# Ones-products moved behind the states, their PSUM tile and the second output product's in another ring, and D times x summed into y first

**Trace summary.** The page is one execution under the profiler, slowest core; times in us unless marked ns, Lnnn a source line. Parts: engine busy times, 40 slices in busy tenths (PEclk is TensorE's granted clock), DMA queues, the critical chain, the costliest instruction groups (busy, mean ns, idle before and its releaser), DMA issues.

```text
span 2152.1 us, 27982 instructions
## 1 busy us (share of the span) xinstructions
PE 1901.9 (88%) x9936; PEld 1531.5 (71%) x9936; DVE 1453.8 (68%) x2124; ACT 1308.6 (61%) x2532; POOL 824.2 (38%) x632
## 2 busy tenths in 40 slices
PE   5588798989999898989898989898989888799897
PEld 4466677767777787777776777777767766677686
DVE  4477867786768677877778676868786877523212
ACT  4677657575757575767666666666766665323232
POOL 2122425243525252434433433444242523345353
PEclk9799999999999999999999999999999999999998
DMA  3325332342334232524152324332443242113342
GB/s 101 135 86 150 98 118 73 117 121 89 110 97 141 83 116 79 159 71 129 62 153 63 130 69 147 91 110 90 126 106 99 91 134 87 54 59 108 98 118 74
DMA packets 134249, 222.95 MB, mean 104 GB/s; under 512 B 11616, under 2 KB 65632, under 8 KB 125664
## 3 DMA queue, kind: packets, MB, share of 16 engines
q1 hardware_dynamic: 134112, 221.17, 34.1%
HBM read 215.88 MB, written 5.24 MB: 103 GB/s over the span
## 4 chain that ended last, share of the span: by engine, by line
PE 54%; DVE 22%; ACT 10%; issue 8%; DMA 4%; POOL 2%; SPq 0%; ACTq 0%; POOLq 0%; DVEq 0%
PE bank L1199 13%; PE bank L1201 12%; PE bank L1200 12%; PE bank L1259 5%; DVE ssum L916 4%; PE bank L1269 4%; DVE x_ch L822 3%; DMA raw<-w_stream 3%; PE bank L1253 3%; DVE x_ch L885 3%; DVE pm L867 3%; ACT pm L639 2%; PE bank L1236 2%; ACT sw_h L567 1%; DVE ytmp L876 1%
## 5 line engine op out<-in xcount | busy, mean ns | idle before, releaser
L437 POOL TENSOR_TENSOR sw_l<-raw,sw_h 128x512 fp32r<-128x512 f32 x334 | 463.3, 1394 | 871.8 <-ACT sw_h L567 871.6
L1199 PE MATMUL bank<-xT_h,sw_h 128*128 128x512 f32 x1336 | 550.9, 412 | 11.8 <-DVE x_ch L822 7.6
L1201 PE MATMUL bank<-xT_l,sw_h 128*128 128x512 f32 x1336 | 526.4, 394 | 0.0
L1200 PE MATMUL bank<-xT_h,sw_l 128*128 128x512 f32 x1336 | 526.3, 394 | 0.0
L822 DVE SCALAR_TENSOR_TENSOR x_ch<-bank,cpar,x_ch 128x511 f32<-128x511 f32 (+2 forms) x384 | 286.8, 747 | 66.0 <-ACT x_ch L615 57.0
L639 ACT ACTIVATE pm<-pm,gs 128x128 f32<-128x128 f32 x1024 | 321.3, 396 | 0.0
L1199 PEld LDWEIGHTS bank<-xT_h,sw_h 128*128 128x128 f32 x1336 | 255.5, 191 | 77.8 <-issue 17.2
L1200 PEld LDWEIGHTS bank<-xT_h,sw_l 128*128 128x128 f32 x1336 | 255.6, 191 | 56.6 <-issue 7.1
L1201 PEld LDWEIGHTS bank<-xT_l,sw_h 128*128 128x128 f32 x1336 | 254.4, 190 | 55.8
L615 ACT ACTIVATE x_ch<-bank,cpar 128x512 f32<-128x512 f32 x128 | 99.5, 777 | 268.7 <-PE bank L1201 267.8
L1199 PE MATMUL bank<-wo_h,yT_h 128*128 128x512 f32 x600 | 249.0, 415 | 7.7 <-POOL yT_l L473 7.7
(11 more groups left out here) (116 smaller groups left out, 2650.1 us busy)
## 6 DMA issues: line engine op xcount, KB each, us to landing
raw<-w_stream SPq DMA_DIRECT2D x352, 256.0 KB, 3.2
pm<-css SPq DMA_DIRECT2D x64, 1024.0 KB, 4.8
ebc<-ecs SPq DMA_DIRECT2D x96, 256.0 KB, 6.2
raw<-f_stream SPq DMA_DIRECT2D x92, 256.0 KB, 2.8
acc<-x_in SPq DMA_DIRECT2D x8, 256.0 KB, 4.3
gsd<-acc SPq DMA_DIRECT2D x2, 1024.0 KB, 4.4
gs<-gsd SPq DMA_DIRECT2D x16, 128.0 KB, 3.0
x_ch<-x_in SPq DMA_DIRECT2D x8, 256.0 KB, 5.2
```

The lines of the kernel that those rows point to most:

```text
L437: pool.tensor_tensor(sw_l[:, d, :], src, sw_h[:, d, :].bitcast(fp32), ALU.subtract).then_inc(s_lo, 1)
L1199: pe.matmul(to, lh, rh, start=first, stop=False)
L1200: pe.matmul(to, ll, rh, start=False, stop=False)
L1201: return pe.matmul(to, lh, rl, start=False, stop=last)
```

**Timings so far.**

- median of 3 runs: 2156.13 us (2144.61 to 2159.21)
- the profiled execution: 2153.94 us, its span 2152.1 us
- TensorE busy: 1901.9 us, 88%
- VectorE busy: 1453.8 us, 68%
- ScalarE busy: 1308.6 us, 61%
- GpSimd busy: 824.2 us, 38%
- granted TensorE clock, mean: 0.938
- one yT_l on GpSimd (L473), mean: 1481 ns
- reduction of the squares (L916), at 1037.38: 1.88 us
- a stretch 3: ones-products (L1276) at, first matmul of product z (L1199) at: 1067.68 us, 1071.67 us
- PE wait for st, L899 and L903, whole run: 7.6 and 5.2 us

**Reference program.**

```python
# attention part, for each of 2 batches x 8 groups ("units"), 512 tokens in 4 chunks of 128
xBC = silu(conv(proj_xBC)); x, B, C = split(xBC)
Y   = Ydiag(scores * Lmat, xdt) + exp(cs) * (C @ carried_state) + x * D
yg  = Y * silu(gate)
rstd = rsqrt(mean(yg**2 over the group's 1024 channels) + eps)
out = (yg * rstd * norm_w) @ out_proj_w.T        # summed over the 8 groups
# then x + layernorm(out), and a gated feed-forward with low-rank terms, again with layernorm
```

**Patch.**

- The ones-products (`sum_squares`) are issued behind the second half of y and the states, and write a bank of the projections' ring. The second output product z also goes to that ring; only product a stays in the other.
- VectorE takes the mean square behind the second half of y, and the addition of product a behind the state. GpSimd's order is not touched.
- In `y_half`, D times x is added to YD in PSUM first; then the product of YO with the growth is taken in place in ebc, and the two are added. The banks come free at the second of these three operations (s_ye), and the next growth is loaded when the third is done (s_y).

```diff
@@ y_half on VectorE
+                grown = ebc[:, 4 * h:4 * h + 4, :]
+                if c:
+                    dve.wait_ge(s_y, n_y[u, c, h] - 1)
+                for n in range(4):
+                    k = 4 * h + n
+                    x = x_ch[:, u % 3, k, tok(c)]
+                    last = dve.scalar_tensor_tensor(ytmp[:, n, :] if c else x, x, cpar[:, d, PAR_D + k:PAR_D + k + 1], YD[:, tok(n)],
+                                                    op0=ALU.mult, op1=ALU.add)
                 if c:
                     dve.wait_ge(s_e, 32 * ((NC - 1) * u + c))
-                    dve.wait_ge(s_y, n_y[u, c, h] - 1)
-                    dve.tensor_tensor(ytmp[:], YO[:].rearrange("p (k n) -> p k n", k=4), ebc[:, 4 * h:4 * h + 4, :],
-                                      ALU.mult).then_inc(s_ye, 1)
+                    dve.tensor_tensor(grown, YO[:].rearrange("p (k n) -> p k n", k=4), grown, ALU.mult).then_inc(s_ye, 1)
                     dve.wait_ge(s_ye, n_ye[u, c, h])
-                    dve.tensor_tensor(ytmp[:], flat, ytmp[:], ALU.add).then_inc(s_yf, 1)
-                    dve.wait_ge(s_yf, n_yf[u, c, h])
-                    flat = ytmp[:]
-                for n in range(4):
-                    k = 4 * h + n
-                    dst = x_ch[:, u % 3, k, tok(c)]
-                    last = dve.scalar_tensor_tensor(dst, dst, cpar[:, d, PAR_D + k:PAR_D + k + 1], flat[:, n, :], op0=ALU.mult, op1=ALU.add)
+                    last = dve.tensor_tensor(x_ch[:, u % 3, 4 * h:4 * h + 4, tok(c)], ytmp[:], grown, ALU.add)
                 last.then_inc(s_y, 1)
@@ stretches 2 and 3 on VectorE
                         reduced(w, O_AT[c][1])
-                        mean_square(w, c - 2)
-                        add_out(w, O_AT[c][0])
                     if v is not None:
                         y_half(v, c, 1)
-                        if c + 1 < NC:
-                            state(v, c)
+                    if w is not None:
+                        mean_square(w, c - 2)
+                    if v is not None and c + 1 < NC:
+                        state(v, c)
+                    if w is not None:
+                        add_out(w, O_AT[c][0])
@@ stretches 2 and 3 on TensorE
                         project_out(w, O_AT[c][0])
-                        sum_squares(w, c - 2)
                     if v is not None:
                         y_half(v, c, 1)
                         if c + 1 < NC:
                             states(v, c)
                     if w is not None:
+                        sum_squares(w, c - 2)
                         project_out(w, O_AT[c][1])
@@ y_half on TensorE
                     if before[1]:
-                        pe.wait_ge(s_yf, n_yf[before])
+                        pe.wait_ge(s_ye, n_ye[before])
@@ the order of the projections' ring
+                    if c >= 2 and w is not None:
+                        order += [("ssq", w, c - 2), ("out", w, O_AT[c][1])]
```

More of the change, by code:

```diff
@@ L177, in build @@
         n_smm = n_st = early
-        n_ye = n_yf = late
+        n_ye = late
         n_ssq = n_rs = n_rstd = table((u, s) for u in range(NU) for s in range(2))
@@ L188, in build @@
         s_tap, s_xdt, s_pm, s_cb, s_ye = sem("s_tap"), sem("s_xdt"), sem("s_pm"), sem("s_cb"), sem("s_ye")
-        s_yf, s_y, s_yg, s_st, s_std = sem("s_yf"), sem("s_y"), sem("s_yg"), sem("s_st"), sem("s_std")
+        s_y, s_yg, s_st, s_std = sem("s_y"), sem("s_yg"), sem("s_st"), sem("s_std")
         s_red, s_rs, s_acc = sem("s_red"), sem("s_rs"), sem("s_acc")
@@ L214, in xp_order @@
             for t in range(LAST + 1):
+                w = step_units(t)[2]
                 for c in range(NC):
+                    if (t, c) == (LAST, 2):
+                        order += [("T", 0, kt) for kt in range(KT)]
                     order += [s for s in step_slices(t, c) if s[0] != "out"]
-            order += [("T", 0, kt) for kt in range(KT)] + [("A", 0, 0)]
+                    if c >= 2 and w is not None:
+                        order += [("ssq", w, c - 2), ("out", w, O_AT[c][1])]
             for b in range(BATCH):
-                if b:
-                    order.append(("A", b, 0))
+                order.append(("A", b, 0))
                 for o in range(OT):
@@ L238, in m_order @@
                         order += [("xt", v, c, 0), ("xt", v, c, 1)]
[L239 to L245, removed]
+                    if c >= 2 and w is not None:
+                        order.append(("out", w, O_AT[c][0]))
+                    if v is not None and c + 1 < NC:
+                        order += [("st", v, c, 0), ("st", v, c, 1)]
             return order
@@ L255, in m_bank, with out_bank @@
             return bank[5 + M_AT[what] % MB]
+        def out_bank(w, c):
+            return m_bank(("out", w, c)) if ("out", w, c) in M_AT else xp_bank(("out", w, c))
         def next_chunk(t, c):
@@ L333, in load_growth @@
                 if c > 1:
-                    sp.wait_ge(s_ye, n_ye[u, c - 1, 1])
+                    sp.wait_ge(s_y, n_y[u, c - 1, 1])
                 elif u:
-                    sp.wait_ge(s_ye, n_ye[u - 1, NC - 1, 1])
+                    sp.wait_ge(s_y, n_y[u - 1, NC - 1, 1])
                 rows = ecs[b, c, g * GH:(g + 1) * GH, :].rearrange("(k j) l -> j k l", j=2)
@@ L871, in y_half @@
                 dve.wait_ge(s_ymm, n_ymm[u, c, h])
-                flat = YD[:].rearrange("p (k n) -> p k n", k=4)
+                grown = ebc[:, 4 * h:4 * h + 4, :]
[6 more added lines that the diff above has]
+                                                    op0=ALU.mult, op1=ALU.add)
                 if c:
                     dve.wait_ge(s_e, 32 * ((NC - 1) * u + c))
-                    dve.wait_ge(s_y, n_y[u, c, h] - 1)
-                    dve.tensor_tensor(ytmp[:], YO[:].rearrange("p (k n) -> p k n", k=4), ebc[:, 4 * h:4 * h + 4, :],
-                                      ALU.mult).then_inc(s_ye, 1)
+                    dve.tensor_tensor(grown, YO[:].rearrange("p (k n) -> p k n", k=4), grown, ALU.mult).then_inc(s_ye, 1)
                     dve.wait_ge(s_ye, n_ye[u, c, h])
-                    dve.tensor_tensor(ytmp[:], flat, ytmp[:], ALU.add).then_inc(s_yf, 1)
-                    dve.wait_ge(s_yf, n_yf[u, c, h])
-                    flat = ytmp[:]
-                for n in range(4):
-                    k = 4 * h + n
-                    dst = x_ch[:, u % 3, k, tok(c)]
-                    last = dve.scalar_tensor_tensor(dst, dst, cpar[:, d, PAR_D + k:PAR_D + k + 1], flat[:, n, :], op0=ALU.mult, op1=ALU.add)
+                    last = dve.tensor_tensor(x_ch[:, u % 3, 4 * h:4 * h + 4, tok(c)], ytmp[:], grown, ALU.add)
                 last.then_inc(s_y, 1)
@@ L919, in mean_square @@
                 dve.wait_ge(s_ssq, n_ssq[w, s])
-                src = m_bank(("ssq", w, s))[:, 0:4].rearrange("p (c n) -> p c n", c=2)[:, :, 0]
+                src = xp_bank(("ssq", w, s))[:, 0:4].rearrange("p (c n) -> p c n", c=2)[:, :, 0]
                 dve.tensor_scalar(rst[:, 0, 2 * s:2 * s + 2], src, 1.0 / GC, EPS, ALU.mult, ALU.add).then_inc(s_rs, 1)
@@ L930, in add_out @@
                 if g == 0:
-                    dve.tensor_scalar(acc[:, b, c, :], m_bank(("out", w, c))[:], scale, None, ALU.mult).then_inc(s_acc, 1)
+                    dve.tensor_scalar(acc[:, b, c, :], out_bank(w, c)[:], scale, None, ALU.mult).then_inc(s_acc, 1)
                 else:
-                    dve.scalar_tensor_tensor(acc[:, b, c, :], m_bank(("out", w, c))[:], scale, acc[:, b, c, :],
+                    dve.scalar_tensor_tensor(acc[:, b, c, :], out_bank(w, c)[:], scale, acc[:, b, c, :],
                                              op0=ALU.mult, op1=ALU.add).then_inc(s_acc, 1)
@@ L1175, in xp_free @@
                     pe.wait_ge(f_silu, n_tile[a, k])
+                elif kind == "ssq":
+                    pe.wait_ge(s_rs, n_rs[a, k])
+                elif kind == "out":
+                    pe.wait_ge(s_acc, n_acc[a, k])
                 else:
@@ L1191, in m_free @@
                     pe.wait_ge(s_st, n_st[tuple(key)])
-                elif kind == "ssq":
-                    pe.wait_ge(s_rs, n_rs[tuple(key)])
                 else:
@@ L1247, in y_half @@
                     pe.wait_ge(s_st, n_st[u, c - 1, 1])
-                    done = n_ye[u, c, h] - 1
-                    if done:
-                        pe.wait_ge(s_ye, done)
                     for n in range(4):
@@ L1271, in sum_squares @@
             def sum_squares(w, s):
-                m_free(("ssq", w, s))
+                xp_free(XP_AT["ssq", w, s])
                 pe.wait_ge(s_red, n_red[w, 2 * s + 1])
-                to = m_bank(("ssq", w, s))
+                to = xp_bank(("ssq", w, s))
                 for n in range(2):
@@ L1279, in project_out @@
             def project_out(w, c):
-                m_free(("out", w, c))
+                if ("out", w, c) in M_AT:
+                    m_free(("out", w, c))
+                else:
```

(5 more changed lines are left out.)

**Effect.** Slower: a run takes 2.6% more time than it did.

| | kernel before | changed kernel |
|---|---|---|
| median | 2153.46 us (4 runs) | 2208.9 us (2203.09 to 2213.4, 4 runs) |
| ratio to before | | 1.026, 95% interval 1.0215 to 1.0304 |
| span of the profiled execution | 2152.1 us | 2206.1 us |
| granted TensorE clock, mean | 0.938 | 0.938 |

What follows compares the result with a forecast made beforehand. Product z was to wait for the mean square through GpSimd's order, then run at half clock. +3 us for its start, +32 for the clock, -10 for bank waits gave +25 us: 2181 us, between 2125 and 2225.

Steps and rivals of the forecast that it cites:

- the old wait goes: TensorE's wait for VectorE's sum of squares, 106.2 us in 31 waits, goes where the change acts.
- product z would wait for the mean square by way of GpSimd's order: GpSimd takes rstd before product z's low parts; mean square follows second half of y: 5.3 us from sum to product z.
- A stretch 2 gains 1.1 us, a stretch 3 loses 1.3, +3 us in all: Sum's end to product z: 6.4 us (stretch 2) and 4.0 (stretch 3) become 5.3; over 16 of each, about +3 us.
- Product z at half clock, 32 us counted: TensorE idles some 4 us before product z; half clock costs about 2 us each, up to 64 us; half counted.
- 10 us from fewer waits for the state's banks: Fewer TensorE waits for a free bank of the other ring give back about 10 of 12.8 us.
- The way to the other side: Early mean square, idle pieces too short to lower the clock, half of 106.2 us and slow matmuls back: about 2100 us.

**Why the direction was right and the size too small.**

**The main cause.** The change took the mean square behind VectorE's second half of y, while GpSimd still took the power for rstd before the low parts that output product z reads. So product z, which needs neither rstd nor that half of y, waited for both: TensorE idled 121.1 us in 33 waits for low parts, where it had waited 106.2 us for the sum of squares, and in 30 of 32 stretches the granted clock over the first 4.4 us of product z was only 0.50 to 0.66 of full speed. With the low parts made before the power, and nothing else turned, the changed kernel took 2065.8 us in place of 2208.9, against some 2151 of the kernel before. The banks alone (0.9968) and y's arithmetic alone (0.9956) were both slightly faster than before, so neither makes the loss by itself.

**That the old wait goes: right, but not for nothing.** It fell from 106.2 to 0.6 us. In its place TensorE waited 2.7 us in front of the second half of y in 14 of the stretches 2, 39 us in all, for VectorE's first half to free the banks. The forecast took that half to be done some 2.5 us before the sum, and counted no wait for it.

**That product z would wait for the mean square by way of GpSimd's order: right.** This was the base of the forecast of slower by 1.2%, 2181 us. The waits of the changed kernel and the run with GpSimd's order turned show it. The kernel took 2208.9 us, 2.6% slower: the direction and the mechanism were right, and the size was less than half of what came.

**A stretch 2 gains 1.1 us, a stretch 3 loses 1.3, +3 us in all: wrong for the first.** Measured from the end of the sum to product z: +0.14 us in a stretch 2 and +0.97 us in a stretch 3. The forecast added 2.6 us for the half of y, 1.2 for mean square and power and 1.5 for the low part, 5.3 us in all, and let the half of y begin with the end of the sum. In a stretch 2 it began 0.9 us later in the mean (1.15 us in one stretch read row by row), because TensorE's products for that half started only when VectorE had freed the banks, and in that stretch ran at half clock: 2.08 us for eight matmuls that take 1.05 at full clock. And the power took 1.61 us in all 15 stretches 2 in which a state was computed, where it had taken 0.70; from the end of the half of y to the end of the power there passed 1.8 us where 1.2 were counted. The two parts of y and the low part came some 0.3 us cheaper. Over all 32 stretches the start of product z cost 18 us, 15 more than forecast.

**Product z at half clock, 32 us counted: too small.** The forecast worked out up to 64 us, 2 us for each of 32, and counted half of it, with no row for the half. The clock fell in 30 of 32, and product z grew by 1.06 us in a stretch 2 and 1.63 us in a stretch 3, 43 us in all. Eight useless matmuls put into 30 of the waits gave 40 us back by the medians; product z started no earlier with them, and was 16 x (1.33 + 0.72) = 33 us shorter in all, so this part of the loss is the clock and not the wait. The granted clock of the whole kernel, 0.938 before and after, shows nothing of it: TensorE stood at half clock for some 277 us, 270 before, but 115 us of that fell within product z, where it had been 12 us. Half clock moved from the ones-products, y and states to the last product of the stretch. By the rule in the Trainium skill, page "TensorE: Matmul & The Clock Gate", section "Loop structure matters more than you think", a long wait ahead of matmuls makes them run at the lower of the two clocks; the trace agrees, with 0.61 and 0.62 behind waits of 3.4 and 4.2 us. The forecast also took the waits of before to be alike, by their mean of 3.4 us; they were 4.9 us in a stretch 2 and 1.7 in a stretch 3, and the clock was down behind both, at 0.50 and 0.60.

**10 us from fewer waits for the state's banks: wrong.** These waits were 12.8 us before and 13.6 us after, and 12.8 us with the banks alone changed. That kernel gained 0.3%, some 7 us, by other rows: projections waited 1.7 us for VectorE's convolution where they had waited 7.6, and y's products 8.0 us where it had been 10.5. The first of these waits was gone with y's arithmetic alone too, so whether the banks took it away stays open.

**Put together.** Forecast 3 + 32 - 10 = 25 us. Measured 18 + 43 + 0 = 61 us from the stretches, where the spans differ by 54. So three terms of the forecast failed in size, all to the same side: of the 36 us between the two sums 15 are the start of product z, which was to cost 3, 11 are its half clock, of which only half was counted, and 10 are the gain from the state's banks, which did not come.

**The way to the other side.** It was said that the kernel could come to 2100 us if the mean square were early enough, the idle time did not lower the clock and half of the wait came back. None of that happened in the changed kernel. Another way led there: with the power behind the low parts the kernel came to 2066 us. What the change aimed at could be had, and one order on the engine with the least work (38% busy) stood in its way. In the kernel before, the same turn on GpSimd gave nothing (2153.6 us, ratio 0.9996), since TensorE waited there for the sum of squares.

**What to carry to other kernels.**

Where an instruction is moved later on one engine, follow its result through every engine's fixed order, not through the data alone: a thing that needs nothing of it can stand behind one that does. Before a wait is traded for another of the same length, look at what TensorE does behind each, as the lower clock can fall on that. And a change that moves a wait rather than ends it may need one line on a third engine before its worth can be judged.

**What the runs showed that was not expected.**

The power of 128x2 elements on GpSimd took 0.70 us in all 32 stretches before, and 1.61 us in 15 of 32 of the changed kernel: in all of those where it starts while VectorE multiplies the state by gs, both inputs in SBUF. In one of them, lines of the changed kernel:

```profile
1067.53 1.22 DVE L895 TENSOR_TENSOR st<-st,gs 128x1024 f32<-128x1024 f32 x1
1067.69 1.61 POOL L485 TENSOR_TENSOR rst<-rst,half_neg 128x2 f32<-128x2 f32 x1 [8.79 <-DVE rst L924]
```

VectorE's product ends at 1068.75, and the power ends 0.55 us behind it. The Trainium skill, page "SBUF — State Buffer", section "SBUF: two separate sides", says that VectorE with two SBUF inputs and GpSimd take one pair of ports in turn, and that the one who comes second is blocked for the whole instruction. The rows fit that. With GpSimd's order turned the power stands elsewhere: 8 of its 32 still start under that product and take 1.61 to 1.68 us, and the other 24 take 0.70, among them 7 that start under VectorE's next step, which reads one input from PSUM. So the longer power goes with this overlap in every case that was traced, and not with a busy VectorE as such. It stood on the path to product z: 15 x 0.91 = 14 us, an estimate.

TensorE with 240 matmuls more was 40 us faster than without them: they stood in its waits, and product z behind them ran at full clock more often.
